# Eight-core attention and feed-forward kernel: the loop orders of TensorE, VectorE, ScalarE and GpSimd rearranged

## The chip, the cores and the metric

The kernel runs as one program on eight cores of one Trainium2 chip. Each core works on its own slice of 512 tokens, the slices overlap, and the cores do not talk to each other. The metric is the device time in microseconds (us) of the slowest core.

## The reference, cut to what matters

A sequence of 2048 tokens of 128 features goes through a quaternion memory block once and then through six layers. The time lies mostly in the layers:

```python
for i in range(6):
    x = attn_layer(shift_tokens(x), Wqkv[i], q_scale[i], k_scale[i], Wo[i]) + x
    x = ffn_layer(shift_tokens(x), ln_g[i], ln_b[i], W1[i], b1[i], W2[i], b2[i]) + x

# attn_layer: 16 heads of 64, windows of 32 tokens that look one window back
q, k = l2norm(q) * q_scale, l2norm(k) * k_scale      # then rotary tables on both
sim  = einsum(q, k) * 8.0                            # masked, causal in the window
out  = einsum(softmax(sim), v) @ Wo
# ffn_layer: layer norm, then
a, gate = split(xn @ W1 + b1, 2)
y = a * gelu(gate) @ W2 + b2
```

`shift_tokens` moves half of the features one token on, so that a tile of 128 tokens needs the tile before it in the same layer, and the same tile of the layer before.

## The kernel before, in words

A core handles its 512 tokens in tiles of 128. The first two layers have four tiles, the last four layers three (the first tile is no longer needed there), in all 20 tiles, numbered g = 0 to 19 over all layers. A tile passes through these steps:

- `round_x`, `rest_of_x` (VectorE) split x into a rounded and a remaining part; `project` 0 to 5 (TensorE) are six blocks of 512 columns: q (0, 1), k (2, 3), v (4, 5).
- `square` 0 to 3 (ScalarE) squares q and k; `rotate` 0 to 3 (VectorE) multiplies by the rotary tables; `add_halves` (GpSimd, four calls per tile), `fold_squares` (GpSimd), `square_sums`, `guard_sums` and eight small steps `inv_norms` 0 to 7 (VectorE) give the inverse norms; `unit` (GpSimd, two calls) applies them. `evac_v` (ScalarE, two calls) takes v out of PSUM; SyncE moves it through memory into frames.
- `transpose_q`, `transpose_k` (TensorE, two calls each) and `evac_q`, `evac_k` (ScalarE, two and four calls); `mask_scores`, `scores` 0 and 1 (TensorE); `row_max` 0 and 1, `shift_by_max` (VectorE); `probabilities`, the exponential (ScalarE); `row_sums`, `inv_sums` (VectorE).
- `transpose_p` and `evac_p`, `values` 0 and 1 (TensorE), `output` (VectorE), `transpose_o`, `evac_o`, `project_o`, `add_x` (VectorE).
- The feed-forward part: `ffn_centre`, `ffn_square`, `ffn_scale`, `ffn_variance`, `ffn_variances`, `ffn_inv_deviation` and `ffn_diagonal` (GpSimd), `ffn_spread`, `ffn_normalise`, `ffn_gates` (1 is the gate half, 0 the other half), `ffn_gelu` 0 to 2 (ScalarE), `ffn_gated` 0 to 2 (VectorE), `ffn_out`, `ffn_add_x`.

The work is pipelined over tiles: in one pass of its loop an engine works on up to four tiles, and the order of the calls in a pass is written out by hand, once for each of the four engines (loops at lines 439, 605, 985 and 1365). An engine runs its instructions strictly in that order. Engines meet only at semaphores: a step waits for the count of the step that feeds it, and for the count that says that its buffer is free. A pass is called a step below.

The waits that matter here are these. `scores(g, 0)` waits for the first two of the four `evac_k` (line 859). `ffn_gates` waits for `ffn_normalise` (line 948). `mask_scores` writes into the PSUM bank that the gate half used and so waits for all three `ffn_gelu` of the tile that went before (line 849). `ffn_out` waits for all three `ffn_gated` (line 971). `ffn_gelu` waits for the gate half (line 594).

ScalarE's functions come from tables that are loaded. The program never loads one itself. `load_table` (line 565) runs the named function once on one column, and the table loads in the trace stand at that line. The gelu and the exponential need different tables; the copies and squares between them work with either.

Layer weights are split into a rounded and a remaining part by `weights` on ScalarE (line 600) and GpSimd (line 431), and the rotary tables are scaled by `table_half` on GpSimd (line 435); these calls do something only for the first tiles of a layer.

## Time and profile before

| what | value |
|---|---|
| median of 2 runs (lowest to highest) | 486.92 us (486.35 to 487.5) |
| the profiled execution's own time | 489.04 us |
| its span, slowest core (core 3) | 487.4 us |
| spans of the eight cores | 480.3 to 487.4 us |
| mean granted TensorE clock of the cores | 0.927 to 0.947 of full speed |
| busy: TensorE, VectorE, ScalarE, GpSimd | 425.7, 359.9, 332.7, 324.8 us |

The span is the time from the first to the last instruction of a core. A busy engine is one with an instruction in flight, and a matmul's end is modelled, so that a busy TensorE is not one at its peak. About the first 85 us are the quaternion block and the filling of the pipeline, the last 28 us its emptying; between lie the steps of the 20 tiles.

### The profile page before, as it was taken

To read this page: it belongs to the slowest core of one execution; us is meant where nothing else is said; L and a number is where in the kernel's file an instruction comes from. 1 tells how busy PE (TensorE), PEld (TensorE's weight loads), DVE (VectorE), ACT (ScalarE), POOL (GpSimd) and SP (SyncE) were. 2 spreads that over 40 slices of the span, in tenths; PEclk is the share of its full clock that TensorE was granted. 3 is DMA by queue.
4 is the path that set the end of the run, shared out by engine and by line. 5 is a ranking of instruction groups with operands and counts; after the bars stand their busy time and mean duration, and the time that the engine had idled before them with its cause. 6 is when DMAs were issued, how large, how long until landed. Compare 5 with 4: busy or idle time off the path is not lost.

```text
span 487.4 us, 12088 instructions; the slowest of 8 cores (480.3 to 487.4 us)
## 1 busy us (share of the span) xinstructions
PE 425.7 (87%) x4599; PEld 337.9 (69%) x4599; DVE 359.9 (74%) x799; ACT 332.7 (68%) x598; POOL 324.8 (67%) x241
## 2 busy tenths in 40 slices
PE   3768488999999998998979999899899999999684
PEld 2545257787787786776768777778677787787563
DVE  3797766668888788788756887878878878888322
ACT  2652044278887797797748978779778787887642
POOL 6267337486966877869757697696886976755300
PEclk9877557799999999999979999999999999999887
DMA  7851704041561653544616336185263452341300
GB/s 165 242 172 56 243 0 132 39 93 56 118 150 71 128 140 124 131 101 118 127 41 185 126 91 173 45 218 135 84 130 90 130 132 69 64 130 45 86 1 16
DMA packets 24775, 53.66 MB, mean 110 GB/s; under 512 B 2800, under 2 KB 7024, under 8 KB 24720
## 3 DMA queue, kind: packets, MB, share of 16 engines
q1 hardware_dynamic: 24720, 52.91, 41.0%
q8 instruction: 37, 0.61, 0.5%
q14 instruction: 18, 0.15, 0.1%
HBM read 42.08 MB, written 10.81 MB: 109 GB/s over the span
## 4 chain that ended last, share of the span: by engine, by line
PE 52%; POOL 20%; issue 12%; DVE 8%; ACT 4%; DMA 2%; SPq 0%; POOLq 0%; DVEq 0%
PE ps L811 11%; PE ps L818 11%; POOL u L376 7%; PE ps L906 6%; PE ps L864 6%; PE ps L926 6%; POOL u L389 5%; PE ps L965 4%; POOL sq L382 3%; PE ps L974 2%; POOL tabl L367 2%; DMA tr<-in_x 2%; ACT pr L571 1%; POOL frs L394 1%; POOL fdiag L399 1%
## 5 line engine op out<-in xcount | busy, mean ns | idle before, releaser
L1248 DVE TENSOR_TENSOR tr<-ps,tabl 128x1024 f32<-128x1024 f32 x80 | 96.2, 1222 | 42.6 <-ACT sq L541 42.5
L389 POOL TENSOR_TENSOR u<-u,rn 128x1024 f32<-128x1024 f32 x40 | 75.3, 1904 | 75.6 <-DVE rn L1055 75.6
L376 POOL TENSOR_TENSOR u<-tr 128x512 f32<-128x512 f32 x80 | 100.9, 1277 | 10.4 <-DVE tr L1248 10.4
L541 ACT ACTIVATE sq<-ps 128x512 f32<-128x512 f32 x80 | 47.9, 598 | 53.8 <-PE ps L811 51.7
L811 PE MATMUL ps<-whi,xs 128*128 128x512 f32 x240 | 79.3, 413 | 0.0
L811 PE MATMUL ps<-wlo,xs 128*128 128x512 f32 x120 | 58.3, 486 | 5.4 <-issue 3.7
L811 PEld LDWEIGHTS ps<-whi,xs 128*128 128x128 f32 x240 | 48.2, 201 | 7.0
L567 ACT ACT_TABLE_LOAD x40 | 51.3, 1283 | 0.7
L382 POOL TENSOR_TENSOR sq<-sq 128x1024 f32<-128x1024 f32 x20 | 47.5, 2377 | 5.8 <-ACT sq L541 5.8
L563 ACT ACTIVATE kT<-ps 64x512 f32<-64x512 f32 x80 | 47.2, 590 | 2.2 <-PE ps L818 0.8
L906 PE MATMUL ps<-vf,pT 128*32 128x128 f32 x1280 | 44.9, 283 | 0.8 <-ACT pT L576 0.7
L926 PE MATMUL ps<-od,wo 128*128 128x128 f32 x320 | 44.4, 282 | 0.7 <-ACT od L581 0.7
L864 PE MATMUL ps<-kT,qT 128*32 128x128 f32 x1280 | 43.2, 276 | 1.2 <-ACT kT L563 1.1
L818 PE MATMUL ps<-cst,u 128*128 128x128 f32 x320 | 42.2, 275 | 1.4 <-POOL u L389 1.4
L818 PEld LDWEIGHTS ps<-cst,u 128*128 128x128 f32 x320 | 36.9, 142 | 8.4 <-POOL u L389 4.4
L361 POOL TENSOR_TENSOR wlo<-wraw,whi 128x1024 fp32r<-128x1024 f32 x18 | 42.5, 2368 | 0.0
L926 PEld LDWEIGHTS ps<-od,wo 128*128 128x128 f32 x320 | 38.8, 191 | 4.9 <-issue 3.8
L906 PEld LDWEIGHTS ps<-vf,pT 128*32 128x32 f32 x1280 | 33.6, 112 | 8.7 <-ACT pT L576 4.5
L864 PEld LDWEIGHTS ps<-kT,qT 128*32 128x32 f32 x1280 | 32.5, 109 | 7.4 <-ACT kT L563 5.1
L576 ACT ACTIVATE pT<-ps 128x512 f32<-128x512 f32 x40 | 23.6, 589 | 19.8 <-PE ps L818 19.8
L1272 DVE TENSOR_REDUCE mx<-ps 128x8 f32<-128x512 f32 x40 | 27.5, 686 | 9.5 <-PE ps L864 9.5
L965 PE MATMUL ps<-fxn,w 128*128 128x128 f32 (+1 forms) x240 | 32.6, 289 | 0.4 <-DVE fxn L1333 0.4
(186 smaller groups left out, 838.7 us busy)
## 6 DMA issues: line engine op xcount, KB each, us to landing
vf<-v_scratch SPq DMA_DIRECT2D x80, 256.0 KB, 5.1
v_scratch<-vs SPq DMA_DIRECT2D x20, 512.0 KB, 2.7
wraw<-in_wqkv SPq DMA_DIRECT2D x18, 512.0 KB, 7.8
wo<-in_wo SPq DMA_DIRECT2D x6, 512.0 KB, 7.4
w<-in_w SPq DMA_DIRECT2D x6, 341.0 KB, 7.9
w<-in_w SPq DMA_DIRECT2D x6, 192.0 KB, 8.3
od<-in_w SPq DMA_DIRECT2D x3, 341.0 KB, 5.0
tr<-in_x SPq DMA_DIRECT2D x3, 256.0 KB, 8.1
```

The costliest lines, as they stand in the source:

```text
L376: pool.tensor_tensor(uh[:, j, :, :, lo], th[:, j, :, 0, :, lo], th[:, j, :, 1, :, hi], ALU.add).then_inc(added, 1)
L382: pool.tensor_tensor(sh[:, :, 0, :], sh[:, :, 0, :], sh[:, :, 1, :], ALU.add).then_inc(folded, 1)
L389: pool.tensor_tensor(x, x, rn[:, g % 2, j * H:(j + 1) * H].unsqueeze(2).broadcast_to([P, H, DH]), ALU.mult).then_inc((q_normed, k_normed)[ ...
L541: act.activation(sq[:, c * 512:c * 512 + 512], ps[:, QK_BANK[c], :], ACT.Square).then_inc(squared, 1)
L567: act.activation(table_out[:, int(function == ACT.Exp), g:g + 1], table_in[:, :], function)
L811: mm = pe.matmul(ps[:, (QK_BANK + V_BANK)[c], :], xs[:, g % 2, x, :], w[TILES[g][0] % 2][:, cols], start=(i == 0), stop=(i == 2))
L818: mm = pe.transpose(ps[:, bk, j * P:j * P + P], src[:, (4 * b + j) * P:(4 * b + j + 1) * P], ident)
L864: mm = pe.matmul(ps[W * w:W * w + W, S_BANK[b], j * P:j * P + P], qT[:, hp, W * w:W * w + W], kT[:, :, hp, W * w:W * w + 2 * W], start=Fal ...
L906: mm = pe.matmul(ps[W * w:W * w + W, O_BANK[b], j * P:j * P + P], pT[:, hp, W * w:W * w + W], vf[:, :, w, hp * DH:hp * DH + DH], start=Tru ...
L926: mm = pe.matmul(ps[:, Y_BANK, Y_COL:Y_COL + P], wo[L % 2][:, k, :], oT[:, k, :], start=(k == 0), stop=(k == HP - 1))
L965: mm = pe.matmul(ps[0:KT[k], bank, k * P:k * P + P], w1[L % 2][:, first + P * k:first + P * k + KT[k]], fxn[:, :], start=True, stop=True)
L1248: v.tensor_tensor(tr[:, c, :, :].rearrange("p s (h d) -> p s h d", d=DH), q, cs, ALU.mult).then_inc(rotated, 1)
```

## The change

The same instructions are issued, none is added or removed by the source; the order in the four hand-written loops changes, and with it the tile number that a call has within a pass. Where a loop now begins at another place of the cycle, much of the diff is only that shift. As a cycle, this is what differs:

- TensorE: `project` 5 stands ahead of `ffn_spread`; the gate half of `ffn_gates` stands ahead of the first `transpose_p`, the other half between the two `transpose_p`, and both ahead of `values` 0; the second `transpose_k` stands behind `project_o` 1.
- ScalarE: `load_table` of the gelu stands behind `carry_k`, in a pass in which the three `ffn_gelu` of an older tile have run already; `load_table` of the exponential stands between `evac_q` and `square` 2; the second `evac_v` stands right behind `probabilities`. So a pass runs, as a cycle: probabilities, second `evac_v`, first `evac_p`, three gelus, `weights`, second `evac_p`, first `evac_o`, `carry_k`, the gelu's `load_table`, `square` 0, second `evac_o`, `square` 1, `evac_q`, the exponential's `load_table`, `square` 2, `evac_k`, `ffn_square`, `ffn_scale`, `square` 3, first `evac_v`.
- VectorE: the two `row_max` stand together, `ffn_variances` behind them; `ffn_gated` 0 stands behind `guard_sums`, ahead of `inv_norms` 0; `add_x` stands ahead of `rotate` 2; `inv_norms` 5 to 7 stand around `round_x` in another order.
- GpSimd: `table_half` and `weights` both stand ahead of the first `add_halves`, and the second `add_halves` stands behind `fold_squares`, so that three `add_halves` follow it.

SyncE's list is not touched.

```diff
@@ -436,24 +436,22 @@
                 if g in SPLIT_STEP and SPLIT_STEP[g][1] < 2:
                     tables(*SPLIT_STEP[g])
 
-            for g in range(-4, G + 1):
-                if live(g + 4):
-                    table_half(g + 4)
-                if live(g + 1):
-                    add_halves(g + 1, 0, 1)
+            for g in range(-3, G + 1):
+                if live(g + 3):
+                    table_half(g + 3)
+                    weights(g + 3)
+                if live(g + 1):
+                    add_halves(g + 1, 0, 0)
                 if live(g - 1):
                     ffn_inv_deviation(g - 1)
                     ffn_diagonal(g - 1)
                 if live(g + 1):
                     fold_squares(g + 1)
+                    add_halves(g + 1, 0, 1)
                     add_halves(g + 1, 1, 0)
                     add_halves(g + 1, 1, 1)
                     unit(g + 1, 0)
                     unit(g + 1, 1)
-                if live(g + 4):
-                    weights(g + 4)
-                if live(g + 2):
-                    add_halves(g + 2, 0, 0)
 
         @block.scalar
         def _(act):
@@ -603,34 +601,20 @@
 
             act.wait_ge(in_prm, 16)
             for g in range(-5, G):
-                if live(g):
-                    ffn_scale(g)
-                if live(g + 2):
-                    square(g + 2, 3)
-                    evac_v(g + 2, 0)
-                if live(g + 1):
-                    probabilities(g + 1)
-                if live(g):
-                    load_table(ACT.Gelu, g)
                 if live(g + 1):
                     evac_p(g + 1, 0)
                 if live(g):
                     ffn_gelu(g, 0)
-                if live(g + 2):
-                    evac_v(g + 2, 1)
-                if live(g):
                     ffn_gelu(g, 1)
                     ffn_gelu(g, 2)
-                if live(g + 1):
-                    evac_p(g + 1, 1)
                 if live(g + 5):
                     weights(g + 5)
                 if live(g + 1):
+                    evac_p(g + 1, 1)
                     evac_o(g + 1, 0)
                 if live(g + 2):
                     carry_k(g + 2)
-                if live(g):
-                    load_table(ACT.Exp, g)
+                    load_table(ACT.Gelu, g + 2)
                 if live(g + 3):
                     square(g + 3, 0)
                 if live(g + 1):
@@ -641,6 +625,7 @@
                     evac_q(g + 2, 0)
                     evac_q(g + 2, 1)
                 if live(g + 3):
+                    load_table(ACT.Exp, g + 3)
                     square(g + 3, 2)
                 if live(g + 2):
                     evac_k(g + 2, 0, 0)
@@ -649,6 +634,14 @@
                     evac_k(g + 2, 1, 1)
                 if live(g + 1):
                     ffn_square(g + 1)
+                    ffn_scale(g + 1)
+                if live(g + 3):
+                    square(g + 3, 3)
+                    evac_v(g + 3, 0)
+                if live(g + 2):
+                    probabilities(g + 2)
+                if live(g + 3):
+                    evac_v(g + 3, 1)
 
         @block.tensor
         def _(pe):
@@ -982,7 +975,19 @@
 
             pe.wait_ge(masks_ready, 3)
             pe.wait_ge(cleared, 7)
-            for g in range(-3, G):
+            for g in range(-2, G + 1):
+                if live(g + 1):
+                    mask_scores(g + 1)
+                if live(g - 1):
+                    ffn_out(g - 1)
+                if live(g):
+                    transpose_o(g, 0)
+                    values(g, 1)
+                    project_o(g, 0)
+                if live(g + 2):
+                    project(g + 2, 0)
+                if live(g):
+                    transpose_o(g, 1)
                 if live(g + 2):
                     project(g + 2, 1)
                 if live(g + 1):
@@ -992,10 +997,10 @@
                     project(g + 2, 2)
                 if live(g + 1):
                     transpose_k(g + 1, 0)
-                    transpose_k(g + 1, 1)
                 if live(g):
                     project_o(g, 1)
                 if live(g + 1):
+                    transpose_k(g + 1, 1)
                     scores(g + 1, 0)
                 if live(g):
                     ffn_centre(g)
@@ -1006,30 +1011,17 @@
                 if live(g + 2):
                     project(g + 2, 3)
                     project(g + 2, 4)
+                    project(g + 2, 5)
                 if live(g):
                     ffn_spread(g)
-                if live(g + 2):
-                    project(g + 2, 5)
+                    ffn_gates(g, 1)
                 if live(g + 1):
                     transpose_p(g + 1, 0)
                 if live(g):
-                    ffn_gates(g, 1)
                     ffn_gates(g, 0)
                 if live(g + 1):
+                    transpose_p(g + 1, 1)
                     values(g + 1, 0)
-                    transpose_p(g + 1, 1)
-                if live(g + 2):
-                    mask_scores(g + 2)
-                if live(g):
-                    ffn_out(g)
-                if live(g + 1):
-                    transpose_o(g + 1, 0)
-                    values(g + 1, 1)
-                    project_o(g + 1, 0)
-                if live(g + 3):
-                    project(g + 3, 0)
-                if live(g + 1):
-                    transpose_o(g + 1, 1)
             for j in range(OUT_TILES):
                 back(j)
 
@@ -1363,21 +1355,8 @@
                 v.tensor_tensor(yout[:, j, :], yout[:, j, :], x1[:, t, :], ALU.add).then_inc(y_ready, 1)
 
             for g in range(-2, G + 1):
-                if live(g):
-                    row_sums(g)
-                if live(g + 1):
-                    square_sums(g + 1)
-                if live(g - 1):
-                    ffn_gated(g - 1, 0)
-                if live(g + 1):
-                    guard_sums(g + 1)
-                if live(g):
-                    inv_sums(g)
                 if live(g - 1):
                     ffn_gated(g - 1, 1)
-                if live(g + 1):
-                    inv_norms(g + 1, 0)
-                if live(g - 1):
                     ffn_gated(g - 1, 2)
                 if live(g + 1):
                     inv_norms(g + 1, 1)
@@ -1390,34 +1369,46 @@
                     ffn_add_x(g - 1)
                 if live(g + 1):
                     inv_norms(g + 1, 4)
-                    inv_norms(g + 1, 5)
                 if live(g + 2):
                     round_x(g + 2)
                 if live(g + 1):
+                    inv_norms(g + 1, 5)
                     inv_norms(g + 1, 6)
+                    inv_norms(g + 1, 7)
                 if live(g + 2):
                     rest_of_x(g + 2)
-                if live(g + 1):
-                    inv_norms(g + 1, 7)
                 if live(g):
                     output(g, 1)
                 if live(g + 2):
                     rotate(g + 2, 0)
                     rotate(g + 2, 1)
-                    rotate(g + 2, 2)
                 if live(g):
                     add_x(g)
+                if live(g + 2):
+                    rotate(g + 2, 2)
                 if live(g + 1):
                     row_max(g + 1, 0)
+                    row_max(g + 1, 1)
                 if live(g):
                     ffn_variances(g)
                 if live(g + 1):
-                    row_max(g + 1, 1)
                     shift_by_max(g + 1)
                 if live(g + 2):
                     rotate(g + 2, 3)
                 if live(g):
                     ffn_normalise(g)
+                if live(g + 1):
+                    row_sums(g + 1)
+                if live(g + 2):
+                    square_sums(g + 2)
+                if live(g + 1):
+                    inv_sums(g + 1)
+                if live(g + 2):
+                    guard_sums(g + 2)
+                if live(g):
+                    ffn_gated(g, 0)
+                if live(g + 2):
+                    inv_norms(g + 2, 0)
             for j in range(OUT_TILES):
                 finish(j)
```

## Rows read from the trace of the kernel before

**Rows 1.** The page, busy time: engine, busy us (share), instructions.

```profile
PE 425.7 (87%) x4599; PEld 337.9 (69%) x4599; DVE 359.9 (74%) x799; ACT 332.7 (68%) x598; POOL 324.8 (67%) x241
```

**Rows 2.** Groups of instructions, core 3: line, engine, operation, count | busy, mean ns | idle before.

```profile
L567 ACT ACT_TABLE_LOAD x40 | 51.3, 1283 | 0.7
```

**Rows 3.** Timeline, VectorE, core 3: start us, us, engine, line, what; four of twenty `shift_by_max`.

```profile
110.31 1.23 DVE L1278 TENSOR_TENSOR pr<-ps,mx 128x1024 f32<-128x1024 f32 x1
...
243.82 1.22 DVE L1278 TENSOR_TENSOR pr<-ps,mx 128x1024 f32<-128x1024 f32 x1
267.88 1.22 DVE L1278 TENSOR_TENSOR pr<-ps,mx 128x1024 f32<-128x1024 f32 x1
...
440.67 1.22 DVE L1278 TENSOR_TENSOR pr<-ps,mx 128x1024 f32<-128x1024 f32 x1
```

**Rows 4.** Timeline of one step, core 3, TensorE (PEld loads weights); brackets: idle before, releaser.

```profile
131.55 0.66 PE L818 MATMUL ps<-cst,pr 128*128 128x128 f32 x4 [0.39 <-ACT pr L571]
132.04 1.49 PE L965 MATMUL ps<-fxn,w 128*128 128x128 f32 x12
135.05 0.59 PE L855 MATMUL ps<-maskb,identb 128*128 128x512 bf16 x2
135.54 0.91 PE L974 MATMUL ps<-fg,w 128*128 128x128 f32 x6
144.41 0.81 PEld L864 LDWEIGHTS ps<-kT,qT 128*32 128x32 f32 x32 [0.16 <-ACT kT L563]
146.85 0.38 PE L939 MATMUL ps<-cst,fsq 128*128 128x1 f32 x2
150.43 0.66 PE L818 MATMUL ps<-cst,pr 128*128 128x128 f32 x4 [0.42 <-ACT pr L571]
```

**Rows 5.** Timeline of the same step, core 3, ScalarE.

```profile
130.44 1.06 ACT L571 ACTIVATE pr<-pr 128x1024 f32<-128x1024 f32 x1
131.51 1.28 ACT L567 ACT_TABLE_LOAD   x1
132.92 0.58 ACT L576 ACTIVATE pT<-ps 128x512 f32<-128x512 f32 x1
133.39 0.36 ACT L597 ACTIVATE fg<-ps,b 128x128 f32<-128x128 f32 x1
134.12 0.62 ACT L597 ACTIVATE fg<-ps,b 128x128 f32<-128x128 f32 x2
138.15 1.28 ACT L567 ACT_TABLE_LOAD   x1
141.35 1.08 ACT L555 ACTIVATE qT<-ps 128x512 f32<-128x512 f32 x2
142.63 0.60 ACT L541 ACTIVATE sq<-ps 128x512 f32<-128x512 f32 x1 [0.19 <-PE ps L811]
143.15 2.44 ACT L563 ACTIVATE kT<-ps 64x512 f32<-64x512 f32 x4
```

**Rows 6.** Timeline of the same step, core 3, VectorE.

```profile
134.16 0.61 DVE L1257 TENSOR_SCALAR ss<-ss,guard 128x32 f32<-128x32 f32 x1
135.10 0.34 DVE L1341 SCALAR_TENSOR_TENSOR fg<-ps,b,fg 85x128 f32<-85x128 f32 x1
147.34 0.68 DVE L1272 TENSOR_REDUCE mx<-ps 128x8 f32<-128x512 f32 x1
150.33 0.28 DVE L1333 TENSOR_TENSOR fxn<-ps,fxn 128x128 f32<-128x128 f32 x1
```

**Rows 7.** Timeline of the same step, core 3, GpSimd.

```profile
132.22 2.52 POOL L376 TENSOR_TENSOR u<-tr 128x512 f32<-128x512 f32 x2
148.76 2.38 POOL L382 TENSOR_TENSOR sq<-sq 128x1024 f32<-128x1024 f32 x1
```

**Rows 8.** Timeline, TensorE, core 7 (first row), core 3: the longest idle between 90 and 450 us.

```profile
245.85 0.50 PE L811 MATMUL ps<-wlo,xs 128*128 128x512 f32 x1 [3.16 <-issue]
246.70 0.80 PE L811 MATMUL ps<-wlo,xs 128*128 128x512 f32 x1 [3.71 <-issue]
```

## Prediction

> **What bounds the kernel now.** I read the spans of the cores first, then the page's busy times, the chain of waits, and last the timeline of one step, engine by engine. The cores' spans lie within 7.1 us of each other, so one of them stands for all; I take core 3, the slowest. TensorE is busy for most of the span [rows 1], but the share says little: it is an average, and what counts is how the step of one tile closes. The step length is read from one instruction that occurs once per tile, the shift by the row maximum: from 110.31 to 440.67 there are 17 steps in 330.36 us [rows 3]. One of them took 24.06 and holds a pause of 3.71 us that TensorE put down to no engine [rows 8]; the other 16 average (330.36 - 24.06) / 16 = 19.14, and a plain one is 150.43 - 131.55 = 18.88 from one first transpose of the probabilities to the next [rows 4].
>
> In that plain step TensorE is almost a full chain. It waits about 0.4 for the exponential at each end of it [rows 4], and its scores start 0.16 after they could, when ScalarE has copied out the second of four parts of k. So two waits are already closed to within tenths: whatever makes ScalarE's k copies later moves the scores one for one. The steps above 18.88 are those in which GpSimd has a table to scale as well; they cost 0.26 a step on average (19.14 - 18.88).
>
> I cut the step at three events: A, the variance matmul (146.85), to B, the first transpose of the probabilities (150.43): 3.58. B to C, the feed-forward output matmul (131.55 to 135.54): 3.99. C to the next A (135.54 to 146.85): 11.31. Together 18.88 [rows 4].
>
> **The change, part by part.** Nothing is added in the source, so each cost is a place in a queue.
>
> *Table loads.* The trace has 40 loads, all at the line of the one-column calls, two a step; none stands at the gelus or the exponential themselves [rows 2]. So a load comes at the first call that needs the other table. Before, that was always the one-column call: the gelu's load ran right behind the exponential, the exponential's behind the carry copy, while ScalarE would have waited for TensorE anyway [rows 5]. In the new cycle the gelu's one-column call runs when the gelu's table is still in, and loads nothing; the exponential's call and the exponential follow, and then come three gelus. The gelu's load therefore moves to the first gelu itself, behind the first copy of the transposed probabilities. The exponential's load moves between the q copies and the k copies. The count stays at about 40.
>
> *A to B.* The block after the variance is now the gate half of the feed-forward, which waits for the normalise step on VectorE. That ended at 150.33 + 0.28 = 150.61 [rows 6], 0.18 after B. The two maximum reduces now stand together; the second began at 147.34 [rows 6], 0.49 behind A, held by the small variance step, and can gain up to 0.4. I take 3.65 for 3.58, between 3.5 (all of the gain) and 3.95 (none). The last projection, put ahead of the spread matmul, only fills this wait.
>
> *B to C.* TensorE's own work is the same 3.99, in another order. But the mask matmul now has to wait for this: gate half 1.49 / 2 = 0.75, transposes 0.66, signal 0.03, copy 0.58, load 1.28, signal 0.02, gelus 0.25 + 0.62 (from 133.39 to the next start without the v copy in between, and the last two), signal and weight load 0.17, mask 135.54 - 135.05 = 0.49 [rows 4, 5]. Sum 4.85, so 0.86 more. Without the load on the path the sum would be 3.57 and the 3.99 would hold; that is the lower end.
>
> *GpSimd beside VectorE.* The guard step, a few columns wide, took 0.61: it ended at 134.77, when the second of GpSimd's two adds ended (132.22 + 2.52 = 134.74) [rows 6, 7]. Steps of this kind stand still while GpSimd works. After the change three adds follow the fold. The fold began 1.91 after A [rows 7, 4], and will begin up to 0.4 later since the variance step is later; with 2.38 for it and three adds of 1.26 GpSimd is busy until 8.1 to 8.5 behind A. The first gelu ends 3.65 + 0.75 + 0.66 + 0.03 + 0.58 + 1.28 + 0.02 + 0.36 = 7.33 behind A, its product follows until 7.7, and the first inverse-norm step, of the guard's kind and now in front of the other two products, falls into the third add. It waits until 8.5, and the two products, the last of 0.34 [rows 6], end about 0.5 later. The output matmul starts at 9.07 where 3.65 + 4.85 = 8.50 was due: 0.57 more. No row shows that very step beside GpSimd; the nearest row is the guard's, so I take the wait, with 0 and 0.87 (the guard held through all three adds) as ends.
>
> *C to A.* The q copies ended at 142.43, one square began at 142.63, the k copies at 143.15, and the scores at 144.41 [rows 5, 4]. With the load: 142.43 + 0.01 + 1.28 + 0.13 (the load's end to the next work at 132.92, one-column call included) = 143.85 for the square, + 0.52 for the k copies, + half of 2.44, + 0.05 for the scores = 145.64. That is 1.23 more. The second transpose of k behind the projection is on time for its copies. Ends: 0, if TensorE came late to the scores, and 1.41, load and call in full.
>
> *Edits with one answer.* The scaling of tables and weights on GpSimd ahead of the first add takes the table out of the way of the variance chain: the 0.26 a step is gone, but in a longer step it was gone already. The rotation of block 2 comes later, with its square; its reader is the first block of values, a third of a step off. The second v copy is issued earlier, so SyncE's store and loads of v, whose list is unchanged, can only start earlier; they have most of a step. The weight part on ScalarE keeps its place behind the gelus and ahead of the second probability copy, which `values` 1 needs a microsecond later. Costed at nothing; if that cover were gone, the values would start late by what is left of the weight part.
>
> *Sum.* New step: 3.65 + 4.85 + 0.57 + 11.31 + 1.23 = 21.61. Seventeen steps: 367.4, with the one pause kept (24.06 - 18.88 = 5.18) 372.6, against 330.4: +42.2. Before them, the first two score blocks meet the exponential's load but no gelu: 2 x 1.23 = +2.5. After them, one more step has the gelu's load and the emptying has some of it: I estimate +2. Total +46.7 on the profiled execution's 489.04, 535.7. That execution was 2.1 above the median of the runs, so 533.6; forecast 534.
>
> *A rule that would make it worse.* ScalarE has no gap in the trace at a load: it starts 0.01 after the exponential's end (130.44 + 1.06) and the next work follows 0.13 behind it [rows 5]. The Trainium skill (ScalarE: Activation LUTs, What ACT_TABLE_LOAD costs) gives 1.28 us for the load and about 1.38 for a drain, 2.66 a switch. By the row the sum is 534; by the Trainium skill's figure two exposed switches a step would cost 2 x 1.38 x 17 = 47 more, an estimate of 581.
>
> **Rivals.**
> - *Loads exposed, but the inverse-norm step not held by GpSimd.* Against it stands the guard's row, for it that no such step is seen held. Step 21.04; 17 x 0.57 = 10 less: 524.
> - *Only the exponential's load counts*, because the mask is late for another reason. Step 18.88 + 1.23 = 20.11; 341.9 + 5.2 against 330.4, + 3.5 at the ends: 507. Against it: before, the mask came right behind the gelus too.
> - *Not slower: both loads fall into ScalarE's waits.* ScalarE is idle a third of the span, and GpSimd's steps shrink. It decides at the scores: TensorE must come there 1.23 later than the k copies allow now, and at the mask 0.86. Then all steps take 18.88, -4.2, and the reduces give up to 0.3 x 17 = 5: 478. Against it: the 0.16 wait at the scores.
> - *The lower clock.* The step has three waits of about a microsecond. After 3.71 idle on core 3 the next matmul took 0.80, after 3.16 on core 7 it took 0.50 [rows 8], so the upper level (2.4 GHz) outlived a longer wait than any here. If it did not, a step would cost what that one did beside its pause, 5.18 - 3.71 = 1.47: +25, 559.
> - *A switch that empties ScalarE first* and so costs more where work stands right ahead of it. The row of the load, 0.01 behind the exponential, excludes nearly all of it. By the Trainium skill's figure above its time is the estimate of 581.
>
> **How the numbers follow.** Forecast 0.57, no hold 0.2, one load 0.08, not slower 0.07, clock 0.06, longer switch 0.02. The forecast's own range is 520 to 549: with the upper ends of all terms the step is 3.95 + 4.98 + 0.87 + 11.31 + 1.41 = 22.52, +57 and +4.5 at the ends less 2.1, 549; the lower end is half of GpSimd's term and a tenth or two in the others. The range 506 to 549 takes in the no-hold and the one-load case and leaves out the others, 0.15, and the outermost of the forecast's own. A change under 2% can hardly be told from none here. Slower by over 2% (above 497): all but the not-slower case, 0.93; within 2%: 0.04; faster: 0.03, if that case gains a little more than 9 us.
>
> **What would show it.** About 40 table loads, half at the gelu's line, half at the one-column call's. Idle of TensorE ahead of the scores, put down to the k copies, of 1.2 a step; ahead of the mask, put down to the gelus, of 0.8; ahead of the output matmul, put down to VectorE, of 0.5. The first inverse-norm step ending just behind GpSimd's third add would show the hold. Steps of equal length near 21.6, with or without tables. The prediction is wrong if the scores follow the q copies as closely as before, or if the gelu's line holds no load.

## The result, and the profile after

The changed kernel takes 527.29 us (median of 11 runs) where the kernel before, run beside it, takes 487.35: 1.083 times as long, 95% interval 1.080 to 1.086. The ratio leaves out three slow runs of the kernel before (511 to 525 us), which the median of 487.35 contains. The forecast was 534 with a range of 506 to 549, so the time lies inside the range, 7 below the forecast. The profiled execution took 526.57, with spans of 523.4 to 525.0 on the eight cores; core 4, the slowest, is the one read below.

The page comes first: busy time of each engine in us with its share and its instructions, and further down the clock granted to TensorE, in tenths of full speed over 40 slices of the span.

```profile
PE 416.4 (79%) x4579; PEld 336.6 (64%) x4599; DVE 388.7 (74%) x799; ACT 330.4 (63%) x599; POOL 324.2 (62%) x241
...
PEclk9867567799999999999999999999999999999996
```

Against [rows 1] only VectorE is busy longer, 388.7 for 359.9, with the same 799 instructions. Some of its steps have become longer without a change in what they compute. From 106 to 470 us the granted clock is 1.00, its upper level: the lower share of TensorE there is waiting, not slowness.

The step is read as in [rows 3], from the shift by the row maximum; the columns are start and duration in us, engine, line and operation. Timeline of VectorE, changed kernel; two of the twenty:

```profile
113.98 1.21 DVE L1270 TENSOR_TENSOR pr<-ps,mx 128x1024 f32<-128x1024 f32 x1
...
477.65 1.22 DVE L1270 TENSOR_TENSOR pr<-ps,mx 128x1024 f32<-128x1024 f32 x1
```

From 113.98 to 477.65 lie 17 steps, 21.39 on average and all between 21.36 and 21.43. Before, the same 17 took 330.36 [rows 3], now 363.67: 33.3 of the 37.5 that the profiled execution lost (526.57 against 489.04).

Where TensorE waits, changed kernel (who waits, for whom, us in total, times, longest):

```profile
PE ps L857 <- ACT kT L561: 23.5, 19, 1.7
...
PE ps L848 <- ACT fg L595: 17.8, 18, 1.0
...
PE ps L958 <- DVE fxn L1325: 12.9, 20, 0.7
...
PE ps L967 <- issue: 10.8, 18, 0.7
```

In the order of the list these are the scores, the mask matmul, the gates and the feed-forward output matmul. One step in the timeline shows what stands behind each (core 4, all engines; brackets hold the idle time before and its releaser):

```profile
220.14 0.38 PE L932 MATMUL ps<-cst,fsq 128*128 128x1 f32 x2
...
223.61 0.93 PE L958 MATMUL ps<-fxn,w 128*128 128x128 f32 x6 [0.68 <-DVE fxn L1325]
...
224.67 3.74 POOL L376 TENSOR_TENSOR u<-tr 128x512 f32<-128x512 f32 x3
...
225.63 1.28 ACT L595 ACT_TABLE_LOAD   x1
...
226.06 1.17 DVE L1249 TENSOR_SCALAR ss<-ss,guard 128x32 f32<-128x32 f32 x1
226.93 0.87 ACT L595 ACTIVATE fg<-ps,b 128x128 f32<-128x128 f32 x3
227.33 0.35 DVE L1333 SCALAR_TENSOR_TENSOR fg<-ps,b,fg 128x128 f32<-128x128 f32 x1
227.59 0.85 DVE L1040 TENSOR_SCALAR rn<-ss 128x32 int32<-128x32 int32 x1
...
228.08 0.38 PE L848 MATMUL ps<-maskb,identb 128*128 128x512 bf16 x1 [0.99 <-ACT fg L595]
228.37 0.59 DVE L1333 SCALAR_TENSOR_TENSOR fg<-ps,b,fg 128x128 f32<-128x128 f32 x2
...
229.06 0.91 PE L967 MATMUL ps<-fg,w 128*128 128x128 f32 x6 [0.60 <-issue]
...
234.87 1.08 ACT L553 ACTIVATE qT<-ps 128x512 f32<-128x512 f32 x2
...
235.97 1.28 ACT L565 ACT_TABLE_LOAD   x1
...
237.27 0.20 ACT L565 ACTIVATE table_out<-table_in 128x1 f32<-128x1 f32 x1
...
237.85 2.43 ACT L561 ACTIVATE kT<-ps 64x512 f32<-64x512 f32 x4
...
239.10 1.08 PE L857 MATMUL ps<-kT,qT 128*32 128x128 f32 x32 [1.22 <-ACT kT L561]
...
241.54 0.38 PE L932 MATMUL ps<-cst,fsq 128*128 128x1 f32 x2
```

The prediction cut the step at A (variance matmul), B (next block on TensorE, now the gates) and C (output matmul). A to B is 223.61 - 220.14 = 3.47, B to C 5.45, C to the next A 12.48; before they were 3.58, 3.99 and 11.31. Two things can be read off. The exponential's load stands between the q copies and the k copies, and the scores start 1.22 late. And two VectorE steps of 32 columns last as long as GpSimd's three adds let them: the guard step ends at 227.23, where the second of the three adds ends (224.67 + 2/3 of 3.74 = 227.16), and the first inverse-norm step at 228.44, where the third ends (228.41). The other two gated products stand behind the latter and end at 228.96, and the weight load of the output matmul starts 0.07 later, at 229.03.

### The profile page after: what moved, and what is told of

It is laid out like the page before. It is cut to its first block, busy times and chain, and to the rows that moved or that the text cites. A ratio compares the mean times of both kernels' runs of the same rounds, so it can differ in the third digit from the quotient of the medians.

```text
span 525.0 us, 12069 instructions; the slowest of 8 cores (523.4 to 525.0 us)
## 1 busy us (share of the span) xinstructions
PE 416.4 (79%) x4579; PEld 336.6 (64%) x4599; DVE 388.7 (74%) x799; ACT 330.4 (63%) x599; POOL 324.2 (62%) x241
## 4 chain that ended last, share of the span: by engine, by line
PE 48%; issue 16%; ACT 16%; DVE 14%; POOL 3%; DMA 1%; SPq 0%; POOLq 0%; DVEq 0%; ACTq 0%
PE ps L857 8%; PE ps L899 7%; PE ps L811 7%; PE ps L804 7%; PE ps L958 6%; PE ps L919 4%; DVE tr L1240 4%; ACT kT L561 4%; ACT qT L553 4%; PE ps L967 3%; ACT fg L595 2%; ACT sq L539 2%; PE ps L927 2%; DMA tr<-in_x 1%; PE ps L848 1%
## 5 line engine op out<-in xcount | busy, mean ns | idle before, releaser
L804 PE MATMUL ps<-whi,xs 128*128 128x512 f32 x240 | 78.2, 408 | 0.0
L804 PE MATMUL ps<-wlo,xs 128*128 128x512 f32 x120 | 56.2, 469 | 2.9 <-DVE xs L1227 2.1
L394 POOL TENSOR_TENSOR frs<-fvar,exponent 128x1 f32<-128x1 f32 x20 | 11.4, 568 | 73.2 <-DVE fvar L1320 73.2
L811 PE MATMUL ps<-cst,u 128*128 128x128 f32 x320 | 45.5, 276 | 1.4 <-POOL u L389 1.4
L958 PE MATMUL ps<-fxn,w 128*128 128x128 f32 (+1 forms) x240 | 36.3, 290 | 12.9 <-DVE fxn L1325 12.9
L579 ACT ACTIVATE od<-ps 128x512 f32<-128x512 f32 x40 | 23.8, 596 | 33.0 <-PE ps L811 33.0
L811 PEld LDWEIGHTS ps<-cst,u 128*128 128x128 f32 x320 | 38.5, 143 | 7.7 <-POOL u L389 2.8
L958 PEld LDWEIGHTS ps<-fxn,w 128*128 128x128 f32 (+1 forms) x240 | 29.5, 185 | 16.8 <-DVE fxn L1325 16.8
```

Of the source, the lines that this page charges most:

```text
L804: mm = pe.matmul(ps[:, (QK_BANK + V_BANK)[c], :], xs[:, g % 2, x, :], w[TILES[g][0] % 2][:, cols], start=(i == 0), stop=(i == 2))
L811: mm = pe.transpose(ps[:, bk, j * P:j * P + P], src[:, (4 * b + j) * P:(4 * b + j + 1) * P], ident)
L958: mm = pe.matmul(ps[0:KT[k], bank, k * P:k * P + P], w1[L % 2][:, first + P * k:first + P * k + KT[k]], fxn[:, :], start=True, stop=True)
```

## The experiments

The theory that went into them is the prediction's: the exponential's load costs about 1.2 a step at the scores, and the hold of the first inverse-norm step sets when the output matmul starts. Rivals are that the gelu's load counts too, that other moves of the change matter as much, and that GpSimd is only relieved by its new loop. "Step" is the interval of [rows 3] in each kernel's own profile; line numbers shift by a few between kernels. Each ratio is to the kernel before, run beside it, with its 95% interval.

### The table loads

**Both loads back in their old places**, behind the exponential and behind the carry copy of k:

```diff
                     carry_k(g + 2)
-                    load_table(ACT.Gelu, g + 2)
+                    load_table(ACT.Exp, g + 2)
...
-                    load_table(ACT.Exp, g + 3)
                     square(g + 3, 2)
...
                     probabilities(g + 2)
+                if live(g + 1):
+                    load_table(ACT.Gelu, g + 1)
```

> The changed kernel with both one-column calls back in their old places; all other reorderings stay. Theory of two waits in a row: as with the exponential's call alone, 503 to 506, step 20.1 to 20.3, still slower than the kernel before (487) by 3 to 4%, because GpSimd's three adds in a row hold the inverse-norm step. Rival, the two loads are the whole loss: 485 to 490, or below the kernel before since GpSimd's steps with tables no longer last longer.

Measured: 504.85 us, ratio 1.040 (1.037 to 1.044), step 20.19. The list of TensorE's waits no longer names the k copies or the gelus near its head; the output matmul is still late:

```profile
PE ps L968 <- issue: 17.1, 15, 1.1
```

The loads are worth 21.39 - 20.19 = 1.2 a step; 20.19 - 19.14 = 1.05 of the loss remains.

**The gelu's load alone back**, the first and third part of that edit with the exponential's load left where the change has it:

```diff
                     carry_k(g + 2)
-                    load_table(ACT.Gelu, g + 2)
...
                     probabilities(g + 2)
+                if live(g + 1):
+                    load_table(ACT.Gelu, g + 1)
```

> The changed kernel (527 us, step 21.40) with one call moved: the gelu's one-column call stands right behind the exponential again, so its table load leaves the path to the first gelu. Theory of two waits in a row (the products wait for the inverse-norm step that GpSimd holds, as well as for the gelus): the mask wait of about 1 us goes, but the output matmul still starts about 8.9 us behind the variance matmul, because the held step still ends with GpSimd's third add; step 21.3 to 21.4, time 525 to 527. Rival, each load has a price of its own: the 0.86 a step of the prediction's sum comes back, step 20.5, time 511 to 513.

Measured: 524.35 us, 1.079 (1.076 to 1.083), step 21.40, the same as with the load at the gelu. The wait before the mask is gone from the list, and the one before the output matmul has taken its place:

```profile
PE ps L858 <- ACT kT L561: 21.8, 19, 1.2
PE ps L968 <- issue: 18.2, 16, 1.2
```

So 1.28 us of load off ScalarE's path gain the step nothing as long as the held step on VectorE ends where it does; the 2.9 us by which the time is lower lie outside these steps. The 0.99 in front of the mask was a wait, not a cost.

**The exponential's load alone back**, first try:

```diff
                     carry_k(g + 2)
+                    load_table(ACT.Exp, g + 2)
                     load_table(ACT.Gelu, g + 2)
...
-                    load_table(ACT.Exp, g + 3)
```

> The changed kernel with one call moved: the exponential's one-column call stands behind the carry copy again, ahead of the q copies, in place of the gelu's call. Theory: the k copies follow the q copies at once, the wait ahead of the scores falls from 1.22 to under 0.3, step 20.15 to 20.3, time 503 to 506 (19 score blocks at 1.23). Rival, the load only fills a wait that another engine would cause there (GpSimd's unit step, the rotation): step stays above 20.9, time above 517.

Measured: 533.18 us, 1.099 (1.094 to 1.103), step 21.82: slower than the change. The edit was not the one that it was meant to be. The gelu's call was left standing behind the exponential's, so the exponential's table was put out again at once and had to be loaded once more at the exponential itself. Groups of table loads (line, engine, count, busy, mean ns, idle before):

```profile
L565 ACT ACT_TABLE_LOAD x38 | 48.8, 1283 | 0.4
L569 ACT ACT_TABLE_LOAD x20 | 25.7, 1283 | 0.3
L595 ACT ACT_TABLE_LOAD x19 | 24.4, 1283 | 0.3
```

That is four loads a step, 77 in these rows. It answers another question: a load between the shift and the exponential is exposed at the probabilities (TensorE waits 9.6 us for them in all), and two loads in a row behind the carry copy make the second copy of the attention output late, for which the q transposes wait (18.1). The question it was meant for went to the next kernel.

**The exponential's load alone back**, with the gelu's call taken out, so that the gelu's load stays at the gelu:

```diff
                     carry_k(g + 2)
-                    load_table(ACT.Gelu, g + 2)
+                    load_table(ACT.Exp, g + 2)
...
-                    load_table(ACT.Exp, g + 3)
```

> The changed kernel with only the exponential's load back behind the carry copy, and the gelu's one-column call taken out, so that two loads a step are left and the gelu's stays at the first gelu. Theory: the wait ahead of the scores goes, 1.2 a step, and the rest of the step stays; step 20.1 to 20.3, time 503 to 506, the same as with both calls back. Rival, each load has a price of its own: as the theory says for the scores, but then both calls back is faster than this by 0.86 x 18 = 15 us, so this lies near 520.

Measured: 506.20 us, 1.043 (1.040 to 1.046), step 20.19, the same as with both loads back. Two of TensorE's three longest waits there:

```profile
PE ps L847 <- ACT fg L595: 13.7, 18, 0.8
...
PE ps L966 <- issue: 10.9, 18, 0.7
```

The gelu's load and the wait for it are still there and cost nothing beside the hold; the exponential's load costs 1.2 a step (C to A is 11.27 here, 12.48 with it).

**ScalarE's changed loop alone in the kernel before**, everything else as it was:

```diff
                     carry_k(g + 2)
-                if live(g):
-                    load_table(ACT.Exp, g)
+                    load_table(ACT.Gelu, g + 2)
...
+                    load_table(ACT.Exp, g + 3)
                     square(g + 3, 2)
```

and with these the rest of that loop as the change has it.

> The kernel before with only ScalarE's loop of the changed kernel. Theory: the scores wait 1.23 more; in the old order of TensorE the mask comes a whole gate block later behind the transposes, so the gelu's load costs only 0.1 to 0.2 there; step 20.2 to 20.3 in place of 19.14 on average, tables included, time 504 to 509. Rival, both loads at the prices of the prediction, 1.23 and 0.86: step 20.97, time 518 to 522.

Measured: 508.26 us, 1.045 (1.043 to 1.047), step 20.34, one of 22.75. The wait at the scores is most of it:

```profile
PE ps L859 <- ACT kT L563: 23.1, 19, 1.6
```

The same 23 us as in the changed kernel, in a kernel whose other three engines run in the old order: ScalarE's loop brings this loss by itself. C to A grows by 1.20, from 11.27 to 12.47; another 0.28 comes between A and C (7.86, where the kernel before has 7.58), and the one long step holds a pause of 1.69 on TensorE that is put down to no engine.

### The hold beside GpSimd

**GpSimd's changed loop alone in the kernel before:**

```diff
-                if live(g + 1):
-                    add_halves(g + 1, 0, 1)
...
                     fold_squares(g + 1)
+                    add_halves(g + 1, 0, 1)
                     add_halves(g + 1, 1, 0)
                     add_halves(g + 1, 1, 1)
```

and with this the rest of that loop as the change has it.

> The kernel before with only GpSimd's loop of the changed kernel. Theory: the first inverse-norm step is held to the end of the third add, about 0.9, the last product and the output matmul behind it come 0.9 later in each step, and the steps with tables are no longer than the others; step 19.7 to 19.9 in place of 19.14 on average, time 495 to 499. Rival, the order of GpSimd is only a relief: all steps 18.9, time 479 to 482.

Measured: 496.47 us, 1.020 (1.018 to 1.023), steps of 19.62 to 19.69 but for two in a row of 22.15 and 20.05; the first of these holds a pause of 2.41 on TensorE that is put down to no engine. The table no longer lengthens some steps; instead all are about as long as the long ones were. The first inverse-norm step in the kernel before, in the step of [rows 6], then GpSimd and VectorE of this kernel:

```profile
135.02 0.17 DVE L1048 TENSOR_SCALAR rn<-ss 128x32 int32<-128x32 int32 x1
```

```profile
192.04 3.73 POOL L376 TENSOR_TENSOR u<-tr 128x512 f32<-128x512 f32 x3
...
193.97 0.61 DVE L1255 TENSOR_SCALAR ss<-ss,guard 128x32 f32<-128x32 f32 x1
194.84 0.97 DVE L1046 TENSOR_SCALAR rn<-ss 128x32 int32<-128x32 int32 x1
```

The adds end at 195.77 and the inverse-norm step at 195.81. In the kernel before it came up 0.28 behind the end of the two adds (134.74 [rows 7]) and took 0.17. GpSimd's loop is enough to produce the hold, with the other three engines in the old order.

**GpSimd's old loop in the changed kernel:**

```diff
+                if live(g + 1):
+                    add_halves(g + 1, 0, 1)
...
                     fold_squares(g + 1)
-                    add_halves(g + 1, 0, 1)
                     add_halves(g + 1, 1, 0)
                     add_halves(g + 1, 1, 1)
```

and with this the rest of that loop as it was before.

> The changed kernel with GpSimd's loop alone put back as it was before (two adds behind the fold of the squares, where the change has three). Theory: the running adds end one add (1.25) earlier, the guard step is still held to the end of the second of them, the first inverse-norm step no more; the output matmul then gains what moving that step behind the products gained (0.42 a step), step 20.9-21.0, 519-521 us. Rival: the hold comes of VectorE's own new order and stays whatever GpSimd does (step 21.4, 526-528 us), or the third add, put elsewhere, delays the inverse deviation and gives back what it saves (21.2 or more, 524 us or more).

Measured: 513.79 us, 1.053 (1.048 to 1.059), step mostly 20.71. VectorE and GpSimd there:

```profile
237.34 2.52 POOL L376 TENSOR_TENSOR u<-tr 128x512 f32<-128x512 f32 x2
...
238.72 1.17 DVE L1251 TENSOR_SCALAR ss<-ss,guard 128x32 f32<-128x32 f32 x1
...
240.27 0.17 DVE L1042 TENSOR_SCALAR rn<-ss 128x32 int32<-128x32 int32 x1
```

The adds end at 239.86, the guard at 239.89, and the inverse-norm step is not held: 0.17. B to C is 4.77 instead of 5.45. This is the no-hold case of the prediction, and it gains more than the 519 to 521 expected of it. The yardstick had been the next kernel, run earlier, which gives part of its gain back. Here the gelu's load may cost something again: A to C is 8.24, and 7.61 in the last kernel below, where the load stands behind the exponential and the products in another order. No run changes that load alone without the hold.

**The first inverse-norm step behind the gated products**, GpSimd as changed:

```diff
                     ffn_gated(g - 1, 1)
                     ffn_gated(g - 1, 2)
                 if live(g + 1):
+                    inv_norms(g + 1, 0)
                     inv_norms(g + 1, 1)
...
                     ffn_gated(g, 0)
-                if live(g + 2):
-                    inv_norms(g + 2, 0)
```

> The changed kernel with only the first inverse-norm step moved behind the two products that stood behind it; both table loads stay where they are. Theory: the products follow the gelus at once, the output matmul starts 0.5 earlier, step 20.85 to 20.95, time 517 to 519. Rival, the hold is covered by the gelu's load: no change, 526 to 528. Rival, the held step then only comes later and delays the inverse norms, the unit step and the transposes of q: no change in the step, but a new wait of TensorE at the q transposes.

Measured: 520.22 us, 1.072 (1.068 to 1.075), step 20.98. B to C falls to 4.68, by 0.77, but C to A grows from 12.48 to 12.83. The step gains 0.42, a little less than expected. Where the 0.35 went stands in the waits, in total, times and longest, of TensorE's weight loads:

```profile
PEld ps L811 <- DVE od L1284: 6.7, 19, 0.8
```

The o transposes wait some 0.33 a step for the first normalisation of the attention output, which now stands behind the held step; the next kernel shows it more clearly.

### Both causes together

**Loads back and the inverse-norm step behind the products**, the two edits above in one kernel:

> The changed kernel with both one-column calls back in their old places and the first inverse-norm step behind the two products. Theory (the loads and the hold by GpSimd's third add are the whole loss): against the run with both calls back (505 us, step 20.19) the output matmul starts 0.97 earlier, the guard alone is still held to the end of the second add; step 19.2, time 486 to 489, the same as the kernel before. Rival, the held step comes later and pushes the inverse norms, the unit step and the transposes of q: step 19.6 or more, time 494 or more.

Measured: 497.23 us, 1.022 (1.020 to 1.025), step 19.79. The theory missed: 486 to 489 had been due. The timeline of that step, VectorE and TensorE:

```profile
235.32 0.53 DVE L1041 TENSOR_SCALAR rn<-ss 128x32 int32<-128x32 int32 x1
...
235.99 0.69 DVE L1285 TENSOR_TENSOR od<-ps,ri 128x512 f32<-128x512 f32 x1
...
236.73 0.65 PE L812 MATMUL ps<-cst,od 128*128 128x128 f32 x4 [0.34 <-DVE od L1285]
```

The held step no longer delays the products but the first normalisation of the attention output, which stands right behind it, and the transposes of o wait 0.34 for that. A held step costs whatever is queued behind it; moving it by two places changes the victim. The rival had the number (494 or more) but another mechanism, the q transposes, which show no such wait.

**The same, with that normalisation put ahead:**

```diff
                     ffn_gated(g - 1, 2)
+                if live(g):
+                    output(g, 0)
                 if live(g + 1):
                     inv_norms(g + 1, 0)
                     inv_norms(g + 1, 1)
-                if live(g):
-                    output(g, 0)
```

> The kernel with all three edits of before (loads back in their old places, first inverse-norm step behind the gated products), and on VectorE the first normalisation of the attention output put ahead of the first inverse-norm step. Theory: the miss of the last kernel was that the inverse-norm step, held behind GpSimd's adds (0.53), stood in front of that normalisation, and the first o transposes waited 0.34 for it; with the order turned round the wait goes, the step falls from 19.79 to 19.4-19.5 and the time by 17 x 0.34 = 5.8 to 489-493 us. Rival: another wait (q transposes, the unit scaling on GpSimd) takes its place, step 19.7-19.8 and 496-498 us.

Measured: 487.32 us, 1.002 (0.999 to 1.004), step 19.23, every third or fourth 19.43 to 19.45. The whole loss is gone: the step fell by 0.56, more than the 0.34 of the wait that was to go. VectorE and GpSimd in that step:

```profile
229.42 3.73 POOL L376 TENSOR_TENSOR u<-tr 128x512 f32<-128x512 f32 x3
...
232.66 0.67 DVE L1285 TENSOR_TENSOR od<-ps,ri 128x512 f32<-128x512 f32 x1
233.26 0.16 DVE L1041 TENSOR_SCALAR rn<-ss 128x32 int32<-128x32 int32 x1
```

The adds end at 233.15, just before the inverse-norm step comes up: 0.16. The normalisation itself, running beside the third add, is not held.

**Further: all three products ahead of the guard step as well**, with the guard ahead of that normalisation:

```diff
                 if live(g - 1):
+                    ffn_gated(g - 1, 0)
                     ffn_gated(g - 1, 1)
                     ffn_gated(g - 1, 2)
+                if live(g + 1):
+                    guard_sums(g + 1)
                 if live(g):
                     output(g, 0)
...
-                    guard_sums(g + 2)
-                    ffn_gated(g, 0)
```

> As the kernel above, and also all three gated products ahead of the guard step, which GpSimd's adds hold for 1.19 at that place. Theory: the feed-forward output matmul still waits 0.21 for the third product in the kernel with three edits; with the guard behind the products that wait goes too, step 19.2-19.3, 486-489 us, which cannot be told from the kernel before. Rival: guard and inverse-norm steps, now later, delay the unit scaling and the q transposes, step 19.5 or more, 492 us or more.

Measured: 499.74 us, 1.026 (1.021 to 1.030), step about 19.65 in most, 19.9 in four, about 22 in three. That is the rival's number, but not its mechanism. Timeline of a plain step, VectorE and TensorE:

```profile
297.85 1.28 DVE L1250 TENSOR_SCALAR ss<-ss,guard 128x32 f32<-128x32 f32 x1
299.05 0.68 DVE L1285 TENSOR_TENSOR od<-ps,ri 128x512 f32<-128x512 f32 x1
...
299.78 0.66 PE L812 MATMUL ps<-cst,od 128*128 128x128 f32 x4 [0.51 <-DVE od L1285]
```

Now the guard is the held step in front of the normalisation, and the transposes of o wait 0.51: the fault of two kernels earlier, by the other of the two held steps. The three long steps hold pauses of about 2 us on TensorE; they come up again below.

**The guard behind the normalisation:**

```diff
-                if live(g + 1):
-                    guard_sums(g + 1)
                 if live(g):
                     output(g, 0)
                 if live(g + 1):
+                    guard_sums(g + 1)
                     inv_norms(g + 1, 0)
```

> The three edits of before, and on VectorE the order products 0, 1, 2, first normalisation of the attention output, guard step, inverse norms, so that neither of the two steps that GpSimd's adds hold stands in front of anything that TensorE waits for. Theory (the hold is the loss, its place decides): the output matmul's last wait of 0.19 goes too and no o transposes wait, step 19.23 - 0.19 = 19.0-19.1, 483-486 us, the kernel before or a little under it. Rival: the guard, now after the first normalisation, makes the inverse norms and with them the unit scaling and the q transposes late (step 19.3 or more, 488 us or more), or the pauses of about 2 us on TensorE that the quicker kernels show take the gain (487 us or more with the step at 19.1).

Measured: 486.64 us, 0.999 (0.997 to 1.002), step 19.20 with some of 19.43. B to C falls from 4.49 to 4.13, as meant, but C to A grows from 11.27 to 11.61. TensorE's first projection of the next tile waits for its operand, which VectorE makes after the inverse norms:

```profile
235.09 0.28 DVE L1228 TENSOR_TENSOR xs<-xT,xs 128x128 fp32r<-128x128 f32 x1
...
235.42 0.19 PEld L805 LDWEIGHTS ps<-wlo,xs 128*128 128x128 f32 x1 [0.32 <-DVE xs L1228]
```

The result lies between theory and rival. Of the rival's chain the head held, the late guard, but not the consumer: it is the projection and not the q transposes that comes late. No version beat the kernel before; this one and the one with the normalisation alone put ahead cannot be told from it.

## Why the prediction was right, and where it missed

**The sum.** Step 21.61 was forecast and 21.39 came: 17 x 0.22 = 3.7 us. The pause of 5.18 that was kept did not come in the changed kernel. The ends were put at +4.5 and came to 37.5 - 33.3 = +4.2, though nearly all of it before the steps (113.98 against 110.31) and 0.5 behind them. And 2.1 was taken off because the profiled execution stood above the median; the one of after stood 0.7 below its own. 5.2 + 3.7 + 0.3 - 2.8 = 6.4 for the 6.3 between 533.6 and 527.29. That the errors of the profiled executions, -2.8, took back part of the others was luck.

**A to B: mis-sized.** 3.65 was chosen between 3.5 (all of the gain) and 3.95 (none); 3.47 came, with all of it. The second maximum reduce starts 0.14 behind A where it was 0.49 [rows 6, 4], and the gates still wait 0.68 for the normalise step. The end of 3.95 does not follow from the rows: the normalise step ended 150.61 - 146.85 = 3.76 behind A, and with the 0.05 from its end to the gates (223.56 to 223.61) that is 3.81 without gain and 3.46 with all of it. With nothing between the two reduces there was no reason to take less. But the 0.18 gained here did not shorten the step, since the hold that follows is counted from A.

**B to C: right in total, in part by luck.** 5.42 against 5.45. What the hold fixes is A to C, and that was to be 9.07 and came to 8.92: the held step ended 8.30 behind A, where 8.5, the later end of 8.1 to 8.5, was taken, and the output matmul began 0.62 behind it, where 0.57 was taken. Since B came 0.18 early as well, B to C looks right. Of the 0.22 of the step 0.15 lies in A to C and 0.06 in C to A. Without the hold the block takes 4.77 (GpSimd's old loop in the changed kernel) where 4.85 was worked out; the hold is then 0.68 where 0.57 was worked out. The hold was rightly reckoned as a point behind A that the output matmul cannot pass, and not as a cost on top of the gelu's load. The two runs with the gelu's load taken away or left bear this out: the step did not move.

**The no-hold rival: too dear by 10.** It was priced at 524 with a step of 21.04, and GpSimd's old loop gives 513.8. The pause of 5.2 did not come there either, and its 17 steps, from 109.38 to 462.40, average 20.77: 17 x 0.27 = 4.6. The two make 9.8 of the 10.

**The guard step.** The sum has no term for it; it stands only in the upper end of 0.87, as held through all three adds. It was held through two, and went from 0.61 [rows 6] to 1.17. In the changed kernel that costs little or nothing, as it ends at 227.23 and the first gelu at about 227.3. In front of the attention output's normalisation it cost 0.44 a step, 19.64 against 19.20 with the guard behind it, and TensorE waited 0.51.

**C to A.** 12.54 forecast, 12.48 measured; the wait at the scores is 1.22 where 1.23 was due. With the exponential's load back it is gone, with ScalarE's loop alone it is there. The costliest single part of the change: 21 us.

**The other rivals.** That only the exponential's load counts (507) describes the kernel with ScalarE's loop alone (508.26), not the change, in which the hold comes on top. That both loads fall into ScalarE's waits (478) needed TensorE to come 1.23 later to the scores, and it stands waiting there for 1.22. For the clock, the stretch from 106 to 470 us shows a granted clock of 1.00 (2.4 GHz) with waits of 0.60 to 1.22 in every step, so the lower level did not come. The prediction's ground against it was misread, though: on core 7 of the kernel before the matmul behind the wait of 3.16 still took 0.50 [rows 8], but from 246.70 to 249.00, right behind it, the granted clock there is 0.50 (1.2 GHz). That wait was not outlived; the waits of the changed kernel, at most 1.22, were.

**The switch that empties ScalarE first.** The load at 235.97 ends at 237.25 and the next work follows at 237.27. Moving it away gains 1.21 a step, less than the load's own 1.28. The Trainium skill (ScalarE: Activation LUTs, What ACT_TABLE_LOAD costs) has a drain of 1.38 on top of 1.28; here the measurement decides, and nothing of a drain is seen at a switch with ScalarE busy right ahead of it.

**Signs.** The loads came at the lines foreseen (19 at the gelus, 21 at the one-column calls), steps are equal with and without tables, and the first inverse-norm step ends at the end of the third add. One sign missed: the wait before the output matmul was to be put down to VectorE, and the trace puts it to no engine. The products' end, 0.07 ahead of the weight load, and the experiments settle whose it is.

**Where the loss comes from.** Taking back the loads alone gains 22.4 us, GpSimd's loop alone 13.5, and the loads with two places on VectorE's list 40, down to the kernel before. What is left of the change then, TensorE's new order and GpSimd's third add in it, neither gains nor loses in sum: with the other causes gone the 17 steps average 19.29, against 19.14 before without its pause and 19.43 with it.

## What to carry to other kernels

A step on VectorE that GpSimd can hold is to be counted with everything queued behind it: move it and the wait moves to whatever stands next, so look for the place where nothing that TensorE needs is near, or shorten the run of GpSimd work beside it. A table load costs what its place costs: the same 1.28 us was worth 1.21 a step ahead of the k copies and nothing ahead of the gelus, as long as another limit, the held step, lay later. Of several waits that end one after the other only the last is a cost, and an experiment that removes one alone tells which it is.

## What the runs showed of the hardware

The hold is narrower than "small steps stand still". Beside GpSimd's adds only two steps were seen to stretch, both tensor_scalar of 32 columns with source and target in SBUF: the inverse-norm step from 0.17 to 0.85 and 0.97, and the guard from 0.23, where it came up behind the adds (the kernel with ScalarE's loop alone), to 0.61 [rows 6], 1.17 and 1.28. The kind alone does not decide it: a third tensor_scalar from SBUF to SBUF, of one column (line 1311), took 0.21 wholly inside the adds of the kernel before (126.19), as it did elsewhere. The reduces (1.21), the reciprocal (0.24), the gated products (0.25 to 0.35) and the normalisation (0.67 to 0.69) ran at their usual times beside them. A waiting step is let in at the end of the add that is running, even where GpSimd's next add follows at once: the guard ended at the second of three adds, the inverse-norm step at the third. The Trainium skill (SBUF — State Buffer, Who interferes with whom) names tensor_scalar among the forms that can take the port pair shared with GpSimd, when its operands allow, and says that whoever has it keeps it for its whole instruction while the other blocks; the rows of the two held steps agree, with ends that meet within 0.07 us.

The pauses of [rows 8] came back in some of the experiments, such as those with ScalarE's or GpSimd's loop alone, and most often with the products ahead of the guard step. There core 3 shows three, at two places in the code, while between 100 and 500 us the changed kernel has no wait above 0.7 on any core that is put down to no engine:

```profile
PE ps L805 <- issue: 4.2, 2, 2.1
PE ps L933 <- issue: 2.2, 1, 2.2
```

After the first of them, the stretches of that core with their length, busy times and instructions of TensorE, its weight loads, VectorE, ScalarE and GpSimd, then granted clock, share of the DMA engines and GB/s:

```profile
251.60:252.40 0.80, 0.80 (x4) 0.67 (x4) 0.00 (x0) 0.00 (x0) 0.00 (x0) 1.00 0.00 0
252.40:255.00 2.60, 2.60 (x8) 2.01 (x7) 1.23 (x1) 1.77 (x3) 1.73 (x1) 0.52 0.01 3
```

A wait of 2.11 was followed, in the second row, by a stretch near the lower level, 1.2 GHz, which the waits of up to 1.22 in the changed kernel between 106 and 470 us were not. With GpSimd's loop alone the wait of 2.41 was followed by a granted clock of 0.59 on average from 348.50 to 352.00. What makes the pauses was not tried; it stays open. On core 3 the three long steps hold 6.8 us over three plain ones (22.16, 21.82 and 21.80 against 19.65), and the plain ones, 0.41 longer than with the normalisation alone put ahead, some 7.
